# Recurrent attention: the subtraction of the softmax maximum moved up in VectorE's order

**Profile.** How to read it: one execution, slowest core, us unless ns; L and a number is a source line. 1 busy time by engine, 2 the same in 40 slices (tenths; PEclk the granted TensorE clock), 3 DMA queues, 4 the chain that set the end, 5 groups by cost and what they waited for, 6 DMA issues and landing times. The chain is left out here.

```text
span 759.2 us, 19815 instructions; the slowest of 8 cores (749.2 to 759.2 us)
## 1 busy us (share of the span) xinstructions
PE 654.3 (86%) x8323; PEld 524.2 (69%) x8323; DVE 485.8 (64%) x1066; ACT 353.7 (47%) x763; POOL 256.1 (34%) x275
## 2 busy tenths in 40 slices
PE   3668889989997867988976899998999999789897
PEld 2556778878886756877864656676856667768786
DVE  3577767766767665798785575475366554356865
ACT  3456443543453213543431477753477753435321
POOL 2466433234222003331366065634045630123100
PEclk7767778877899997999998999999999999879999
DMA  8443111322111006700000000000000040000000
GB/s 193 96 107 78 45 45 44 80 59 51 45 45 32 15 5 193 242 1 1 1 1 0 0 2 2 1 1 1 0 1 2 2 172 1 0 1 0 5 25 28
DMA packets 12440, 30.79 MB, mean 41 GB/s; under 512 B 1984, under 2 KB 6848, under 8 KB 11584
## 3 DMA queue, kind: packets, MB, share of 16 engines
q1 hardware_dynamic: 12352, 29.53, 14.5%
HBM read 19.03 MB, written 2.10 MB: 28 GB/s over the span
## 5 line engine op out<-in xcount | busy, mean ns | idle before, releaser
L1710 POOL TENSOR_TENSOR c_prob<-c_prob,c_inv 128x512 f32<-128x512 f32 (+1 forms) x48 | 44.5, 931 | 83.9 <-DVE c_inv L2063 83.7
L1864 ACT ACTIVATE c_prob<-c_s_ps,c_nmax 128x256 f32<-128x256 f32 (+1 forms) x128 | 56.3, 447 | 31.6 <-DVE c_nmax L2055 31.3
L1001 POOL TENSOR_TENSOR a_swap<-a_swap,a_consts 128x512 f32<-128x512 f32 x16 | 26.7, 1666 | 129.1 <-DMA a_swap<-a_raw 129.1
L2055 DVE TENSOR_REDUCE c_nmax<-c_s_ps 128x2 f32<-128x512 f32 (+1 forms) x64 | 39.8, 622 | 43.7 <-PE c_s_ps L2306 43.5
L76 PE MATMUL a_w_ps<-a_xT_hi,a_wqk_hi 128*128 128x256 f32 x128 | 44.5, 348 | 8.8 <-ACT a_raw L1055 6.3
L77 PE MATMUL a_w_ps<-a_xT_hi,a_wqk_lo 128*128 128x256 f32 x128 | 41.2, 322 | 0.0
L78 PE MATMUL a_w_ps<-a_xT_lo,a_wqk_hi 128*128 128x256 f32 x128 | 41.0, 320 | 0.0
L2323 PE MATMUL c_t_ps<-c_consts,c_prob 128*128 128x128 f32 x224 | 38.4, 288 | 0.0
L76 PEld LDWEIGHTS a_w_ps<-a_xT_hi,a_wqk_hi 128*128 128x128 f32 x128 | 30.2, 236 | 10.8 <-issue 6.5
L1054 ACT ACTIVATE a_expo<-a_w_ps 128x512 f32<-128x512 f32 x32 | 19.3, 603 | 38.4 <-PE a_w_ps L78 34.9
L1458 PE MATMUL a_w_ps<-a_v,a_pT 32*32 32x64 f32 x1024 | 20.2, 234 | 19.7 <-ACT a_v L1032 16.7
(11 more groups left out here) (383 smaller groups left out, 2162.0 us busy)
## 6 DMA issues: line engine op xcount, KB each, us to landing
a_swap<-a_raw SPq DMA_DIRECT2D x64, 128.0 KB, 2.4
b_wgu_raw<-ffn_wgu_d SPq DMA_DIRECT2D x9, 256.0 KB, 3.1
a_wqk_raw<-attn_wqk_d SPq DMA_DIRECT2D x4, 512.0 KB, 8.2
c_w_raw<-attn_w SPq DMA_DIRECT2D x2, 1024.0 KB, 16.8
d_wgu_raw<-ffn_wgu_d SPq DMA_DIRECT2D x1, 2048.0 KB, 8.6
b_wd_raw<-ffn_wd_d SPq DMA_DIRECT2D x1, 1152.0 KB, 6.4
a_wv_raw<-attn_wv_d SPq DMA_DIRECT2D x2, 512.0 KB, 14.1
a_wo_raw<-attn_wo_d SPq DMA_DIRECT2D x2, 512.0 KB, 4.8
```

The lines of the kernel that those rows point to most:

```text
L1001: nc.gpsimd.tensor_tensor(q_sw, q_sw, table(sin), ALU.mult)
L1710: return eng.tensor_tensor(p, p, inv[:, n % 4].unsqueeze(2).to_broadcast([P, 2, KB])[:, :, keys_], ALU.mult)
L1864: last = nc.scalar.activation(prob[:, n % 4, h, keys_of(i)], s_ps[:, n % 2, h, keys_of(i)], ACT.Exp, bias=nmax[:, n % 4, h:h + 1], accum_o ...
L2055: nc.vector.tensor_reduce(nmax[:, n % 4], s_ps[:, n % 2, :, keys_of(i)], AX.X, ALU.max, negate=True).then_inc(max_ready, 1)
```

**Old kernel.**

| what | value |
|---|---|
| median of 3 runs | 755.37 us (754.84 to 760.64) |
| the profiled execution: its time, span of its slowest core | 761.2 us, 759.2 us |
| spans of the 8 cores | 749.2 to 759.2 us |
| PE busy, DVE busy, ACT busy, POOL busy | 86%, 64%, 47%, 34% |

**Task.**

```python
def step(carry, inp):
    mem, z = carry
    q_s, k_s, v_s, qn_s, kn_s = inp          # q_s, k_s rotated; qn_s, kn_s not
    scores = jnp.einsum('bhnd,bhmd->bhnm', q_s, k_s) * SCALE
    scores = jnp.where(mask, scores, -jnp.inf)
    sdpa = jnp.einsum('bhnm,bhmd->bhnd', jax.nn.softmax(scores, axis=-1), v_s)
    sq = elu1(qn_s)
    num = jnp.einsum('bhnk,bhkv->bhnv', sq, mem)
    den = jnp.einsum('bhnk,bhk->bhn', sq, z)[..., None]
    mem_out = num / (den + 1e-06)
    out = beta * mem_out + (1.0 - beta) * sdpa
    sk = elu1(kn_s)
    prev_v = jnp.einsum('bhnk,bhkv->bhnv', sk, mem) / jnp.einsum('bhnk,bhk->bhn', sk, z)[..., None]
    mem = mem + jnp.einsum('bhnk,bhnv->bhkv', sk, v_s - prev_v)
    z = z + sk.sum(axis=2)
    return ((mem, z), out)
```

**Modification.** In VectorE's list the call that subtracts the maximum from the scores now follows the maximum directly. Before, the recalled values of the same segment and the rotation of the keys of a later one stood between them. The instructions are the same.

```diff
                 softmax_max(n)
+                softmax_sub(n)
                 recalled_values(n)
                 rotate_keys(n + 4)
-                softmax_sub(n)
                 softmax_sum(n)
                 add_y(n - 2)
                 softmax_end(n)
```

**After the run.** The kernel needs nearly the same time, 0.39% less.

| | before | after |
|---|---|---|
| median of 21 runs each | 756.49 us | 753.95 us |
| ratio of the undisturbed runs | | 0.9961, 95% interval 0.9945 to 0.9977 |
| profiled execution: its time, span of its slowest core | 761.2 us, 759.2 us | 753.99 us, 752.0 us |
| spans of the 8 cores | 749.2 to 759.2 us | 744.9 to 752.0 us |

The kernel became 0.4% faster, 2.5 us by the medians. That is within 1%, as forecast, but clear of no change. Measured again beside the kernel before on another chip, the change gave 0.9974 (0.9952 to 0.9995).

What follows compares the result with a forecast made beforehand. It took the recurrent attention, ending near 288.8 us, as bound by TensorE's fixed list per segment, served by VectorE and ScalarE: 755.4, minus 0 to 1, plus 0 to 0.45, so 755.2 us, range 752.7 to 758.2.

Steps and rivals of the forecast that it cites:

- Step 1: First segment and segment 11: the exponential's two waits for the subtraction, 3.2 us together, give back at most 1 us.
- Step 2: Middle segment shown: ScalarE runs the 1.05 us memory copy first, then the exponential without a wait, so earlier subtraction changes nothing.
- Step 3: Last segment: the exponential's 5.92 us wait gains nothing; VectorE's 1.62 us wait for the output projection only grows.
- Step 4: One late segment, VectorE without a wait (268.41 us): recalled values, and TensorE behind them, come up to 0.45 us later.
- The rival that it was all the clock: Attention's middle, from the experiments: gain only from fewer cores at lower granted clock, none at equal clock; no chance given.

**Why the prediction was right in its range and wrong in two steps.**

The forecast was 755.2 us (752.7 to 758.2), no change within 1%, from 755.4 us. Measured were 753.95 us and a ratio of 0.9961 (0.9945 to 0.9977): inside the range, but the direction is faster, and the 0.2 us forecast was ten times too small. That it fell inside is owed to the width of the range, 5.5 us. Nor is the closeness of the two times a merit of the sum: 755.4 us was the median of 3 runs, and the median of 21 is 756.49 us.

**The main cause.** In the first segment ScalarE waited 1.83 us (core 0 before) for the subtraction. Behind the exponential stood, in the same queue, the copy of the values that TensorE needs next. With the subtraction early TensorE starts that work 4.75 us behind the memory copy instead of 6.51 us, and the segment takes 14.58 instead of 16.23 us at the same granted clock (0.88 and 0.89). With the early subtraction in this segment alone, the cores' spans fell by 1.30 +- 0.25 us; the whole change, on the second chip, took off 1.94 +- 0.26 us. It is the largest single saving that is tied to a cause. The Trainium skill, "PSUM — Partial Sum Buffer", section "Engine vs sequencer instructions", says that the queues of ScalarE, VectorE and GpSimd are strictly first in, first out; by that rule a wait of one instruction is paid by all behind it, and this case's rows agree: exponential, weight copy and values' copy all start 1.95 to 1.97 us nearer to the memory copy once the wait is gone. That this queue held TensorE was shown by taking only the values' copy out of it: with VectorE's order as before, TensorE then started 5.17 us behind the memory copy. The kernel itself gained nothing by that (0.04 +- 0.21 us), and in the profile its saving was gone after the next segment, as told below. The rest of the gain of the whole change lies outside this segment: some 0.5 us in small waits of the middle segments, and a part with no shown cause.

**Step 1: only a small part of the shorter waits counts ("The other two waits are 3.2 us together, and I give them at most 1 us").** These are the waits for the subtraction in the first segment and in segment 11. This step failed. The prediction followed the exponential's own result, by way of VectorE, and not the work queued behind it. One of the two waits, that of the first segment, was 1.4 to 1.8 us long and came through nearly whole to the end of the segment, 1.65 us; part of it was lost in the next. The other, 1.75 to 1.80 us in segment 11, did not come through: from there to the next memory copy it took 14.6 to 15.0 us before and 14.4 to 15.1 us after. There the next instruction in ScalarE's queue waits for TensorE in any case, on a core before and on one after:

```profile
233.05 0.59 ACT L1074 CAST a_o_hi<-a_w_ps 128x512 fp32r<-128x512 f32 x1 [0.95 <-PE a_w_ps L1471]
```

```profile
226.85 0.59 ACT L1074 CAST a_o_hi<-a_w_ps 128x512 fp32r<-128x512 f32 x1 [2.87 <-PE a_w_ps L1471]
```

The wait for the subtraction has become a longer wait for TensorE, 2.87 instead of 0.95 us.

**Step 2: in the middle segments the exponential does not wait.** This failed by a little, many times. The row it rested on came from the slowest core, whose TensorE ran at 0.81, and there it is true: the exponential starts 0.91 us behind the start of the memory copy. On cores at full clock it did wait. Core 0 before, two engines, one middle segment:

```profile
140.60 1.05 ACT L1080 COPY a_mem<-a_m_ps 128x1040 f32<-128x1040 f32 x1
141.25 0.42 DVE L1255 TENSOR_TENSOR a_prob<-a_s_all,a_smax 128x256 f32<-128x256 f32 x1
141.70 0.42 ACT L1068 ACTIVATE a_prob<-a_prob 128x256 f32<-128x256 f32 x1
```

And core 0 after:

```profile
140.99 1.04 ACT L1080 COPY a_mem<-a_m_ps 128x1040 f32<-128x1040 f32 x1
141.91 0.44 ACT L1068 ACTIVATE a_prob<-a_prob 128x256 f32<-128x256 f32 x1
```

1.10 us from copy to exponential before, 0.92 us after: 0.18 us, too short for the trace to list as idle time, since consecutive instructions of an engine overlap a little. Such waits stand in segments 1, 3, 4, 5 and 7 to 10, but only three of these become shorter by the change: 4 and 8 (12.66 to about 12.5 us) and 10 (10.34 to 10.19 us), together some 0.5 us at an equal clock. With the early subtraction in segments 1 to 10 alone the cores' spans fell by 0.46 +- 0.28 us.

**Step 3: the last segment's wait (5.92 us) is worth nothing, since VectorE waits for the output projection next.** This held at an equal clock. After the change the exponential waits 3.74 us there, and VectorE then waits 4.04 us in place of 1.62 us for the output projection. With the early subtraction in segments 11 to 15 alone the tail of the attention took 24.50 us, 24.41 us on a core of the kernel before, both at 0.86. These kernels' cores were still 0.71 +- 0.30 us shorter. What that comes from stays open.

**Step 4: the subtraction delays the recalled values by up to 0.45 us.** Nothing of it was seen: where VectorE idled it fitted, even at 1.06 us, and where it did not (268.41 us before, 261.78 us after) the step between memory copies stayed 10.05 us. The forecast's 0 to 0.45 us for it measured nothing.

**What the clock took back.** The prediction had no term for TensorE's clock. In the kernel before TensorE idled 4.28 us in segment 0 (core 0), and then ran at 0.50 (1.2 GHz) from about 73.0 to 76.5 us; segment 1 was at 1.00. In the profiled execution of the change four of the eight cores idled about 2.5 us there, kept 1.00 through segment 0 (14.5 us), and were at 0.50 in segment 1 instead, on core 1 from about 89.5 to 95.5 us behind idle times of 2.3 and 1.3 us. Segment 1 then took 18.4 to 18.7 us, against 16.5 us at 1.00. Where segment 0 still had its stretch at 0.50 (mean 0.88), segment 1 kept 1.00 and 16.6 to 16.8 us. Over both segments the cores with a mean clock of 0.93 or more took 32.7 +- 0.2 us in the mean of three profiled executions with the early subtraction in segment 0, and 33.2 +- 0.1 us in four with the late one: about 0.5 us stayed by then, less than the 1.3 us of the spans, and no run shows where the rest lies. When only ScalarE's order was changed, so that the values' copy did not wait, segment 0 became 1.0 us shorter and the spans did not change at all (0.04 +- 0.21 us).

**The rival that it was all the clock.** On the chip where both ran side by side, 12 of 168 cores in the undisturbed runs of the kernel before had a mean clock under 0.93, and 0 of 80 with the whole change. Over all runs it was 28 of 416 and 0 of 232. Yet the cores above 0.93 became shorter by 1.94 us too, some 1.6 us of it at equal clock, so the clock is not the whole of it. Such cores still weigh in the kernel's time, which is that of its slowest core. On the first chip the runs before without such a core have a median of 757.07 us, all undisturbed ones 757.61 us, 0.5 us apart. On the second it is 755.37 and 756.59 us, so 1.2 us of the 2.3 us to the change's 754.29 us go with such cores. Why they were missing after the change is open: with a part of the change alone they were there (6 of 72 with segment 0 alone, 12 of 80 with segments 1 to 15).

**What to carry to other kernels.**

Price a wait by all that stands behind it in its engine's queue, not by its own result: here a copy queued three instructions behind the exponential was what TensorE waited for, and in the segment where the next instruction waited for TensorE anyway, the same wait was free. A saving in one segment is not yet one of the kernel: look at the next segment and its clock too. Read such slack on a core at full clock as well as on the slowest one, for the slow core's TensorE can hide waits of the other engines. And look at the first rounds of a pipeline by themselves, since there two engines may collide that do not meet later.

**What the runs showed of the hardware.**

A saving of 1.0 us in one segment could vanish in the next, where the mean granted clock was 0.81 instead of 1.00 (15.20 then 18.38 us), because some 7 us of it were at 0.50. With 1.65 us saved, part of it stayed. Less idle time of TensorE in segment 0 (2.5 instead of 4.3 us) did not keep the lower clock away: on four of the eight cores with the whole change it came in segment 1, which took 18.4 to 18.7 us there, against 16.5 to 17.0 us on the cores of the kernel before that ran at 0.93 and more.

Some cores ran at neither of the two levels. Core 3 of the kernel before had a granted clock of 0.81 over eight segments, and showed it in most windows of 1 us as well; the same stretch at 0.97 on core 0 follows.

```profile
103.63:225.56 121.93, 112.32 (x3026) 99.21 (x3027) 84.57 (x173) 56.78 (x101) 40.09 (x33) 0.81 0.23 55
```

```profile
100.07:214.49 114.42, 102.66 (x3026) 89.89 (x3027) 81.88 (x173) 57.42 (x101) 39.50 (x33) 0.97 0.24 59
```

That costs such a core 7.5 us. The Trainium skill, "TensorE: Matmul & The Clock Gate", section "Seeing it yourself", tells of a third state of 13/16 of the clock for a whole die once three of its cores run dense matmuls. The figure agrees (13/16 is 0.81). The extent does not: here two of the four cores of each die had it (2 and 3, 4 and 5), while the other two ran at 0.96 to 0.97 in the same stretch.
